# Other engine orders in the distance stage, and the last batch skewed on chip

### What does this kernel compute?

```python
# x: (8, 100, 256), ctx_1024: (8, 361, 256)
x = x + _L0_xattn_ref(ctx_1024, _layernorm(x, axis=-1))
# inside, per batch; the matrix is 100 x 361 here, rows from x, columns from ctx
def _pairwise_euclidean(a, b):
    aa = jnp.sum(a * a, axis=-1)[:, None]
    bb = jnp.sum(b * b, axis=-1)[None, :]
    ab = a @ b.T
    return jnp.sqrt(jnp.maximum(aa + bb - 2.0 * ab, 0.0))
def col_step(left, inp):
    d_ij, up, diag = inp
    r = d_ij + jnp.minimum(jnp.minimum(up, left), diag)
    return (r, r)
...
x = x + _L0_ffn_ref(_layernorm(x, axis=-1), ...)
```

### Which lines change?

ScalarE does the squares of the context earlier, in another order with the turned copies and the roots; x of the second pair is loaded by the sync queue. VectorE takes the statistics and norms of the last two pairs one pair after the other, and adds the halves of the third and fourth pair earlier. TensorE has 15 in place of 17 idle matmuls at the start, and `dots(1)` and `turn_x(1)`, `dots(5)` and `turn_x(3)` change places. The last batch is not stored: ScalarE's queue copies its rows straight from `turned` into one partition of `big` for each block and way (16 copies). The sync queue issues all 16 skewed reads of the other seven batches.

```diff
@@ -44,7 +44,7 @@
 BIG = 1e30
 EPS = 1e-5
 RING = 5
-IDLE = 17
+IDLE = 15
 SOON = 12
 TOP = 2
 ST = 128
@@ -265,6 +265,7 @@
         s_rows = [sem(f"distance_rows_stored{g}") for g in range(PG)]
         s_soon = [sem(f"first_columns_of_block_skewed{k}") for k in range(KB)]
         s_late = [sem(f"later_columns_of_block_skewed{k}") for k in range(KB)]
+        s_last = [sem(f"last_batch_of_block_skewed{k}") for k in range(KB)]
         s_cell = sem("cost_steps")
         s_differ = sem("choices_subtracted")
         s_choice = sem("choices_found")
@@ -346,8 +347,15 @@
                             turned[TURN * d:TURN * d + JH, b:b + n, :]).then_inc(s_rows[b // 2], 16)
 
         def skew(queue, k, j0, j1, done):
-            queue.dma_start(big[k:128:KB, k + j0:k + j1, :],
-                            rows_out[j0:j1, :, k * BR:(k + 1) * BR].rearrange("j q r -> q j r")).then_inc(done[k], 16)
+            n = (NB - 1) * WAYS
+            queue.dma_start(big[k:n * KB:KB, k + j0:k + j1, :],
+                            rows_out[j0:j1, 0:n, k * BR:(k + 1) * BR].rearrange("j q r -> q j r")).then_inc(done[k], 16)
+
+        def skew_last(queue, k):
+            for d in range(WAYS):
+                p = ((NB - 1) * WAYS + d) * KB + k
+                queue.dma_start(big[p:p + 1, k:k + JH, :],
+                                turned[TURN * d:TURN * d + JH, NB - 1, k * BR:(k + 1) * BR]).then_inc(s_last[k], 16)
 
         def load_gate_up(queue, e, p, q):
             for k, proj in enumerate((gate_proj, up_proj)):
@@ -359,6 +367,7 @@
         def _(sp):
             load_x(sp, 0)
             load_ctx(sp, 0)
+            load_x(sp, 1)
             load_x(sp, 2)
             for g in range(1, PG):
                 load_ctx(sp, g)
@@ -371,17 +380,16 @@
             for d in range(WAYS):
                 sp.wait_ge(s_dist, 2 * (PG - 1) + d + 1)
                 store_rows(sp, NB - 2, 1, d)
-            sp.wait_ge(s_dist, 2 * PG + 1)
-            store_rows(sp, NB - 1, 1, 0)
             for g in range(PG):
-                sp.wait_ge(s_rows[g], 32 if g < PG - 1 else 64)
-            for k in range(0, KB, 2):
+                sp.wait_ge(s_rows[g], 32)
+            for k in range(KB):
                 skew(sp, k, 0, SOON, s_soon)
-            for k in range(0, KB, 2):
+            for k in range(KB):
                 skew(sp, k, SOON, JH, s_late)
             for k in range(KB):
                 sp.wait_ge(s_soon[k], 16)
                 sp.wait_ge(s_late[k], 16)
+                sp.wait_ge(s_last[k], 16 * WAYS)
             sp.dma_start(attn_w[:, :, :], attn_t).then_inc(s_small, 16)
             for c in range(CN):
                 sp.dma_start(ctxn[0:CROWS[c], c, :, :], ctx_n[c * 128:c * 128 + CROWS[c], :, :]).then_inc(s_cn[c], 16)
@@ -541,8 +549,6 @@
         def _(act):
             act.wait_ge(s_pool, 2)
             nc.scalar.activation(std[:, 1, 0:1], eps[:, 0:1], ACT.Sqrt)
-            act.wait_ge(s_pool, POOL_FIRST)
-            load_x(act, 1)
 
             def first_deviation(g):
                 act.wait_ge(s_var, g + 1)
@@ -571,29 +577,24 @@
 
             first_deviation(0)
             copy_turned_x(0)
+            squares(0)
             first_deviation(1)
-            squares(0)
             copy_turned_x(1)
             first_deviation(2)
             first_deviation(3)
             squares(1)
+            squares(2)
             copy_turned_x(2)
+            squares(3)
             distances(0, 2)
-            squares(2)
             copy_turned_x(3)
             distances(2, 2)
-            squares(3)
             distances(4, 2)
             distances(6, 1)
             distances(7, 1)
             act.wait_ge(s_dist, 2 * PG + 2)
-            store_rows(act, NB - 1, 1, 1)
-            for g in range(PG):
-                act.wait_ge(s_rows[g], 32 if g < PG - 1 else 64)
-            for k in range(1, KB, 2):
-                skew(act, k, 0, SOON, s_soon)
-            for k in range(1, KB, 2):
-                skew(act, k, SOON, JH, s_late)
+            for k in range(KB):
+                skew_last(act, k)
 
             def prepare_gains():
                 act.wait_ge(s_small, 48)
@@ -826,21 +827,21 @@
             norms_by_column(0)
             add_halves(0)
             moments(2)
+            first_norm(2)
             moments(3)
-            first_norm(2)
             first_norm(3)
             norms_by_row(0)
             norms_by_column(4)
             square_out(0)
             add_halves(1)
             square_out(1)
+            add_halves(2)
             square_out(2)
             square_out(3)
-            add_halves(2)
             norms_by_row(4)
+            add_halves(3)
             square_out(4)
             square_out(5)
-            add_halves(3)
             square_out(6)
             square_out(7)
 
@@ -885,6 +886,7 @@
             for s in range(W):
                 if s < KB:
                     dve.wait_ge(s_soon[s], 16)
+                    dve.wait_ge(s_last[s], 16 * WAYS)
                 if SOON <= s < SOON + KB:
                     dve.wait_ge(s_late[s - SOON], 16)
                 nc.vector.stream_shuffle(cost[:, s + 1, 0:1], cost[:, s, BR:BR + 1], above).then_inc(s_cell, 1)
@@ -1270,8 +1272,8 @@
             turn_x(0)
             stay_awake(2)
             dots(0)
+            dots(1)
             turn_x(1)
-            dots(1)
             turn_norms(0)
             norms(0)
             norms(1)
@@ -1282,13 +1284,14 @@
             norms(2)
             norms(3)
             dots(4)
+            turn_x(3)
             dots(5)
-            turn_x(3)
             norms(4)
             norms(5)
-            for b in (6, 7):
-                dots(b)
-                norms(b)
+            dots(6)
+            norms(6)
+            dots(7)
+            norms(7)
 
             def keep_awake(n, o=3):
 
```

### Where does the old version spend its time?

The page is one execution under the profiler, slowest core; times in us unless marked ns, Lnnn a source line. Parts: engine busy times, 40 slices in busy tenths (PEclk is TensorE's granted clock), DMA queues, the critical chain, the costliest instruction groups (busy, mean ns, idle before and its releaser), DMA issues.

```text
span 351.6 us, 6539 instructions
## 1 busy us (share of the span) xinstructions
PE 281.6 (80%) x1907; PEld 245.8 (70%) x1908; DVE 169.2 (48%) x848; ACT 99.6 (28%) x383; POOL 61.6 (18%) x80
## 2 busy tenths in 40 slices
PE   8985477880002999848899999999999999999991
PEld 3763456880002777423789999999999999999980
DVE  3944688879999678879212222112222122221220
ACT  2583034344777556530201011010110110101100
POOL 1710000000000005412202221122220222200111
PEclk9997599996555899958999999999999999999998
DMA  7822979940000000023786699979678767687111
GB/s 191 240 69 68 119 256 340 423 203 0 2 0 3 1 0 2 1 73 119 234 300 155 201 296 317 342 193 297 208 251 253 206 173 213 229 254 236 32 15 17
DMA packets 36287, 57.39 MB, mean 163 GB/s; under 512 B 10037, under 2 KB 17557, under 8 KB 34881
## 3 DMA queue, kind: packets, MB, share of 16 engines
q10 hardware_dynamic: 19818, 32.33, 27.7%
q1 hardware_dynamic: 13376, 20.62, 18.4%
q0 software_dynamic: 3072, 4.20, 7.5%
HBM read 52.23 MB, written 4.91 MB: 163 GB/s over the span
## 4 chain that ended last, share of the span: by engine, by line
issue 36%; DVE 24%; PE 20%; POOL 7%; DMA 7%; ACT 3%; POOLq 0%; DVEq 0%; SPq 0%; ACTq 0%
POOL out L522 5%; DVE reach L953 5%; DMA out<-big,target 4%; PE bank L1486 3%; DVE cost L895 3%; PE bank L1255 2%; DVE below L935 2%; PE bank L1388 2%; DVE reach L932 2%; PE bank L1230 2%; POOL cost L504 2%; DVE cost L890 1%; PE bank L1261 1%; DMA cost<-normed_rows,fetch 1%; PE bank L1498 1%
## 5 line engine op out<-in xcount | busy, mean ns | idle before, releaser
L1486 PE MATMUL bank<-big,weights 128*128 128x128 f32 x1024 | 119.7, 276 | 0.8 <-DVE big L1169 0.8
L1486 PEld LDWEIGHTS bank<-big,weights 128*128 128x128 f32 x1024 | 118.1, 192 | 1.9 <-DVE big L1169 1.1
L1178 DVE TENSOR_TENSOR big<-cost,bank 128x512 f32<-128x512 f32 x32 | 22.0, 687 | 110.8 <-PE bank L1486 75.1
L1498 PE MATMUL bank<-weights,big 128*128 x256 | 60.9, 381 | 0.4 <-issue 0.3
L736 ACT ACTIVATE cost<-bank 128x512 f32<-128x512 f32 x32 | 19.1, 597 | 146.9 <-PE bank L1486 146.9
L1498 PEld LDWEIGHTS bank<-weights,big 128*128 128x128 f32 x256 | 46.2, 191 | 5.9 <-issue 1.0
L1296 PE MATMUL bank<-attn_w,ident 128*128 128x256 f32 x38 | 11.2, 457 | 33.7 <-DVE reach L953 33.7
L504 POOL DMA_INDIRECT cost<-normed_rows,fetch x16 | 16.3, 1020 | 116.2 <-PE bank L1473 103.4
L1296 PEld LDWEIGHTS bank<-attn_w,ident 128*128 128x128 f32 x38 | 8.6, 233 | 35.6 <-issue 34.1
L522 POOL DMA_INDIRECT out<-big,target x16 | 25.3, 1583 | 36.5 <-DVE big L1185 32.9
L483 POOL TENSOR_TENSOR xn<-xn,shift_row 100x512 f32<-100x512 f32 x4 | 5.0, 1270 | 118.0 <-ACT xn L692 118.0
(11 more groups left out here) (257 smaller groups left out, 379.8 us busy)
## 6 DMA issues: line engine op xcount, KB each, us to landing
weights<-gate_proj ACTq DMA_DIRECT2D x30, 512.0 KB, 5.9
weights<-up_proj ACTq DMA_DIRECT2D x30, 512.0 KB, 7.1
weights<-down_proj SPq DMA_DIRECT2D x8, 1024.0 KB, 16.2
shared<-ctx_t SPq DMA_DIRECT2D x8, 300.0 KB, 6.6
ctxn<-ctx_n SPq DMA_DIRECT2D x2, 1024.0 KB, 6.1
weights<-gate_proj SPq DMA_DIRECT2D x2, 512.0 KB, 11.9
weights<-up_proj SPq DMA_DIRECT2D x2, 512.0 KB, 13.2
distance_rows<-turned SPq DMA_DIRECT2D x6, 143.8 KB
```

Source lines behind the costliest of these rows:

```text
L1178: nc.vector.tensor_tensor(hidT[:, q, :, :], act_g[:, q, :].rearrange("p (f j) -> p f j", f=4), bank[2 + q][:, :].rearrange("p (f j) -> p f ...
L1486: last = nc.tensor.matmul(bank[2 * k + q][:, f * ST:(f + 1) * ST], gate_up_w[:, p, k, c, o:o + 128], tT[:, p, c, :], start=(c == 0), stop= ...
L1498: last = nc.tensor.matmul(bank[6][:, 0:H], hidT[:, q, f, :], down_w[:, bass.ds(at + o, H)], start=(q == 0 and f == 0), stop=(q == 1 and f ...
```

### How fast was the old version?

| what | value |
|---|---|
| time, median of 3 runs | 351.3 us (349.61 to 356.64) |
| profiled execution: own time, span | 353.34 us, 351.6 us |
| busy: TensorE, VectorE, ScalarE, GpSimd | 281.6, 169.2, 99.6, 61.6 us |
| TensorE done with the distances; last roots done | 31.4 us; 33.1 us |
| first step of the recurrence (its wait before) | 37.61 us (3.19 us) |
| one step of the recurrence, start to start | 0.66 us |
| granted TensorE clock, 22 to 28 us; 28 to 33; 33 to 38; 38 to 57 | 0.97; 0.69; 0.65; 0.82 |
| VectorE, a pair of batches: statistics, their sums, norms | 0.74, 0.25, 0.73 us |
| VectorE: halves of squares added (a pair); squares out (a batch) | 0.91 us; 0.59 us |
| ScalarE: squares of a pair; roots of a pair, each half | 1.41 us; 0.80 us |
| skewed reads issued from | 35.1 us, 8 by each of two queues |

### Faster or slower?

Run time went up by 2.7%.

| | before | after |
|---|---|---|
| time, median | 350.99 us (4 runs) | 361.45 us (4 runs, 359.25 to 363.62) |
| profiled execution: own time, span | 353.34 us, 351.6 us | 362.2 us, 360.5 us |
| ratio after / before | | 1.027, interval 1.022 to 1.032 |
| last roots done, next issue starts | 33.14 us | 34.79 us |
| step 0 of the recurrence | 37.64 us | 38.52 us |

A forecast was written before the change was run, and what follows sets the result against it. One chain was taken to bound the kernel: last two batches' distances, DRAM store, skewed reads, 57 serial VectorE steps. 4.3 us gained less 0.5 us for copies gave 351.3 - 3.8 = 347.5 us; predicted 347.3 us, between 343.8 and 350.8 us.

The forecast's parts named there:

- I take 0.35 us each, and a loss near 0.5 us.: ScalarE's 16 on-chip copies, issued one after another: 0.35 us per copy, costing the kernel near 0.5 us.
- The strongest way to slower: Copies at 0.8 us or more, landing slowly in one partition: blocks 7 us late, near 354 us; slower by over 2%: 0.04.
- the 4.3 us by which the recurrence was to start earlier: First of VectorE's serial steps: expected at 33.3 in place of 37.6 us.
- 3.6 us gained by TensorE: Last distances: TensorE's 1.78 us wait for the last sum of squares vanishes, and full clock brings about 1.8 us more.
- 1.5 us given back for a new wait: TensorE at the second pair's sum: VectorE's new order makes it wait about 1.3 us; about 1.5 us taken back.
- 2 us for the saved trip to DRAM: Last batch skips its store and skewed read; the other seven start theirs 1 to 2 us ahead: first step some 2 us earlier.
- The sync queue's eight first reads at 0.62 us just keep pace: Skewed reads on the sync queue: the first eight, at 0.62 us each, just keep up with the 0.66 us steps.
- a later step 8 moves the end by as much: VectorE's serial steps: bringing the first step forward moves the end by as much, if every block arrives in time.

### Why was the prediction wrong?

- **Main cause.** The kernel went from 351.0 to 361.5 us because 16 on-chip copies leave one queue one after another at 0.75 to 0.80 us each. VectorE's recurrence needs one block of the matrix in each of its first eight steps, every block needs two of these copies, and a step takes only 0.66 us. In the profiles, steps 0 to 8 took 13.03 us in place of 5.24, 7.8 us of the 8.9 us that the span grew: about 6.5 us by the pace of the issue, 1.3 us because the last copies also took longer to land after their issue (2.9 us in place of 1.6). Why they did was not tested. With half of the copies issued by GpSimd and nothing else changed, steps 0 to 8 took 6.40 us and the kernel 352.9 us against 353.2 us of before (ratio 0.999). With all engine orders as before and only the new way of the last batch, these steps took 12.9 us.
- **The step that failed: "I take 0.35 us each, and a loss near 0.5 us."** The forecast priced the copy near a store out of the on-chip memory (0.27 us) and not like the skewed read that writes into it (0.66 us), though both prices were on the table, and the sum needed to know which applied: 4.6 us of delay by the dearer one against nothing by the cheaper. The measured price was above both, and the loss 7.8 us and not 0.5. The strongest way to slower was named with its mechanism (0.8 us a copy, blocks 7 us late), but its end was put near 354 us, as it kept the 4.3 us by which the recurrence was to start earlier; with both missed the time was 361.5 us, which had a chance of 0.04. A serial queue in front of a chain that waits at every block deserved the chance of a main case.
- **The start of the recurrence failed too: forecast 4.3 us earlier, it came 0.9 us later.** The terms of the forecast (3.6 us gained by TensorE, 1.5 us given back for a new wait, 2 us for the saved trip to DRAM) add up to 4.1 us, not 4.3. Two of them missed, as follows.
- **The new wait of TensorE, priced at 1.5 us, cost 3.4 to 5.0 us.** The wait for the last sum of squares did vanish, and a new one by VectorE's order did appear, as predicted. But it was 2.3 us (1.35 + 0.96) and not 1.3 us, and TensorE's granted clock was 0.50 for some 6 us after it, where the same pair of matmuls took 1.34 us in place of 0.71. The forecast had counted the clock on the gain's side only. The roots ended at 34.8 us, 1.7 us later than before, in the profile; at 33.2 us in another execution of the same kernel. With VectorE's order put back and the rest of the change kept, TensorE waited at most 0.4 us for VectorE, its clock stayed at 1.00, and the roots were done at 29.8 us, 3.4 us earlier than before. So the gain of 3.6 us was sized well, and it was the new wait that took it back: against 29.8 us the roots were 5.0 us late in one execution and 3.4 us in the other. The kernel then took 356.5 us against 359.4 us for the full change on the same chip, but the intervals of these two times overlap.
- **"Some 2 us earlier again" through the saved trip to DRAM was 0.8 us.** From the end of the roots to step 0 it took 3.73 us in place of 4.50 us. The skewed reads did start 1.5 us sooner after the roots (0.46 us in place of 1.96), but the two copies of the first block now came last: they have to be issued (2.1 us for both, as the first cost 1.37 us) and to land (1.6 us). With the engine orders of before it was 3.7 us as well.
- **"The sync queue's eight first reads at 0.62 us just keep pace" failed too.** The reads of seven batches cost 0.79 us each, where those of eight batches had cost 0.62. They cover 14 partitions and no longer 16, and in an execution where these reads ran with no copy beside them, those of 14 partitions cost 0.80 to 0.82 us after the first and those of 16 partitions 0.55 to 0.64 us. With the copies on two queues, these reads were what VectorE still waited for, and steps 0 to 8 took 6.40 us and not 5.24.
- **The sum.** Before step 8: 1.65 us for the later roots, less 0.77 us for the shorter way to step 0, plus 7.79 us for the pace, is 8.67 us; the span grew by 8.9 us. Against the forecast, 5.2 us of the miss are the start of the recurrence and 7.3 us the copies. That a later step 8 moves the end by as much held: from there to the end of the span it took 307.2 to 309.0 us in all profiles.
- **The orders alone** made no difference that can be measured (353.15 against 353.18 us). They exchange one wait of TensorE (1.8 us) and its slow stretch for another. How much the slow stretch costs differs from execution to execution: with the orders of before the granted clock from 28 to 31 us was 0.50 in one profile and 1.00 in another. This may be why the parts do not add up exactly: the new way of the last batch alone 1.0%, the orders alone 0.0%, both together 2.7% in the first comparison and 2.0% on another chip. The interval of the 2.0% overlaps with that of the 1.0%, and what decides the length of a slow stretch was not settled.
- The Trainium skill ("DMA: Bandwidth & Descriptors", section "Rules for kernel authors") says that spreading DMAs over the issuing engines brings no bandwidth and only saves the issuing sequencer's time. The traces agree: the DMA engines' share was 0.47 from 38 to 52 us, most of the time was the sequencer's, and sharing it out gave back 2 to 3%.

### What carries over to other kernels?

Count the DMAs that one queue must issue in front of a chain that waits for them one by one, and price each by the same direction and shape: here some 0.6 us for a write into the on-chip memory whose row or partition count divides by 16, 0.72 to 0.82 us for counts of 10, 14 and 50, and 0.27 us for a store. A trip through DRAM of 4.3 us (1.88 + 2.41) for everything at once can be cheaper than 16 small copies that avoid it. When an order is changed to take a wait from TensorE, look for where the next wait goes, and count what its clock does after it.

### What did the runs show of the hardware that was not expected?

- The price of an issue followed the divisibility of the row or partition count and not the bytes: 10 rows 0.72 us, 48 rows 0.57 to 0.61 us; 14 partitions 0.80 us, 16 partitions 0.56 us (one execution). A copy of one row cost 0.63 us, which divisibility by 16 does not explain.
- The stores, also with 50 rows, cost only 0.27 us. The runs do not show why; divisibility alone does not explain it.
- GpSimd issued copies of the same size at 0.56 us each, cheaper than ScalarE's queue at 0.73 us in the same execution.
- Two queues issuing beside each other hardly slowed one another: 0.73 to 0.76 us a copy of 50 rows alone, 0.72 to 0.85 us beside the reads.
- The first DMA that a queue issues in an execution can cost more. The first copy took ScalarE's queue 1.37 to 1.40 us in the five executions in which it had issued nothing before, and 0.89 us where it had loaded a part of x at the start. The change had moved that load to the sync queue. Only this difference among others was seen; it was not tested by itself.
